# Token features of a language-model block: contiguous mask loads in four chunks, and the attention weights moved up in the queue

## What was changed

It replaces the eight padded mask copies by four plain ones. Ids and masks of four sequences go together, each as one contiguous run of 512 values to all 128 partitions; VectorE multiplies the masks by `keep` (1 below the 28 ids' rows, 0 in the spare ones) into a padded tile of four sequences, `mask_p`, now of floats, whose two border columns GpSimd zeroes once. The chunks of `features` are four of four sequences and run behind the start and passes 0, 1 and 2; `ternary_weights` and `weight_sums` move from pass 1 to pass 2. On SP, `wq_s` and `wv_s` stand behind the first chunk; chunks 2 and 3 stand ahead of `w1_s` and `w2_s`.

```diff
-CHUNKS = ((0, 2), (2, 2), (4, 4), (8, 4), (12, 4))
-CHUNK_OF = (0, 1, 2, 2, 3, 3, 4, 4)
+CHUNK = 4
...
-        mask_p = sb("mask_p", [128, B, T + 2], I32)
+        mask_b = sb("mask_b", [128, B, T], I32)
+        mask_p = sb("mask_p", [128, 4, T + 2])
+        keep = sb("keep", [128, 1])
...
-            sp.dma_start(ids_b[:, 0:2, :], ids[0:2, :].partition_broadcast(128)).then_inc(ld_ids, 16)
-            sp.wait_ge(mzero_ok, 1)
-            for q in range(4):
-                sp.dma_start(mask_p[32 * q:32 * q + 29, 0:2, 1:T + 1], mask[0:2, :].partition_broadcast(29)
-                             ).then_inc(ld_ids, 16)
-            sp.dma_start(ids_b[:, 2:B, :], ids[2:B, :].partition_broadcast(128)).then_inc(ld_rest, 16)
-            sp.wait_ge(mzero_ok, 2)
-            for q in range(4):
-                sp.dma_start(mask_p[32 * q:32 * q + 29, 2:B, 1:T + 1], mask[2:B, :].partition_broadcast(29)
-                             ).then_inc(ld_rest, 16)
+            def load_tokens(n):
+                seqs = slice(n * CHUNK, (n + 1) * CHUNK)
+                for dst, src in ((ids_b, ids), (mask_b, mask)):
+                    sp.dma_start(dst[:, seqs, :].rearrange("p b t -> p (b t)"),
+                                 src[seqs, :].rearrange("b t -> (b t)").partition_broadcast(128)
+                                 ).then_inc(ld_ids[n], 16)
+
+            load_tokens(0)
             sp.dma_start(wq_s[:, :, :], wqT.rearrange("(k p) n -> p k n", p=128)).then_inc(ld_att, 16)
             sp.dma_start(wv_s[:, :, :], wvT.rearrange("(k p) n -> p k n", p=128)).then_inc(ld_att, 16)
+            load_tokens(1)
             sp.dma_start(vw_b[:, :], vw.partition_broadcast(128)).then_inc(ld_small, 16)
...
             def load_ffn():
+                load_tokens(2)
+                load_tokens(3)
...
-            nc.gpsimd.memset(mask_p[:, 0:2, :], 0).then_inc(mzero_ok, 1)
...
+            nc.gpsimd.memset(mask_p[:, :, 0:1], 0.0)
+            nc.gpsimd.memset(mask_p[:, :, T + 1:T + 2], 0.0)
...
-            nc.gpsimd.memset(mask_p[:, 2:B, :], 0).then_inc(mzero_ok, 1)
...
-                if i == 1:
+                if i == 2:
                     weight_sums()
...
-                wait(pe, f_ok, CHUNK_OF[g] + 1)
+                wait(pe, f_ok, g * U // CHUNK + 1)
...
+            nc.vector.tensor_scalar(keep[:, :], rowv[:, :], float(V), None, ALU.is_lt)
...
                 if n == 0:
-                    dve.wait_ge(ld_ids, 80)
-                if n == 1:
-                    dve.wait_ge(ld_rest, 80)
+                    dve.wait_ge(sel_c, 2)
+                dve.wait_ge(ld_ids[n], 32)
+                nc.vector.tensor_scalar(mask_p[:, :, 1:T + 1], mask_b[:, seqs, :], keep[:, :], None, ALU.mult
+                                        ).then_inc(f_c, 1)
...
                 if i == 0:
                     take_tables()
                     features(1)
+                if i == 1:
                     features(2)
-                if i == 1:
                     features(3)
-                    features(4)
+                if i == 2:
                     ternary_weights()
```

More of the change, by code:

```diff
@@ L201, in lm_tower_kernel @@
         h8_f = h8[:, :, :].rearrange("p j t -> p (j t)")
-        ld_ids, ld_rest, ld_pf, ld_emb, ld_tab, ld_ln, ld_qw, ld_att, ld_w1, ld_w2, ld_small = (sem(n) for n in (
-            "ld_ids", "ld_rest", "ld_pf", "ld_emb", "ld_tab", "ld_ln", "ld_qw", "ld_att", "ld_w1", "ld_w2", "ld_small"))
-        zero_ok, mzero_ok, pool_c, row_c, dve_c = (sem(n) for n in ("zero_ok", "mzero_ok", "pool_c", "row_c", "dve_c"))
+        ld_ids = [sem(f"ld_ids{n}") for n in range(B // CHUNK)]
+        ld_pf, ld_emb, ld_tab, ld_ln, ld_qw, ld_att, ld_w1, ld_w2, ld_small = (sem(n) for n in (
+            "ld_pf", "ld_emb", "ld_tab", "ld_ln", "ld_qw", "ld_att", "ld_w1", "ld_w2", "ld_small"))
+        zero_ok, pool_c, row_c, dve_c = (sem(n) for n in ("zero_ok", "pool_c", "row_c", "dve_c"))
         sel_c, const_ok = sem("sel_c"), sem("const_ok")
@@ L860, in features @@
             def features(n):
-                s, m = CHUNKS[n]
-                seqs = slice(s, s + m)
+                seqs = slice(n * CHUNK, (n + 1) * CHUNK)
                 if n == 0:
-                    dve.wait_ge(ld_ids, 80)
-                if n == 1:
-                    dve.wait_ge(ld_rest, 80)
-                nc.vector.scalar_tensor_tensor(out=wlen[:, 0:m, :], in0=mask_p[:, seqs, 0:T], scalar=po[:, :],
-                                               in1=mask_p[:, seqs, 1:T + 1], op0=ALU.mult, op1=ALU.add
-                                               ).then_inc(f_c, 1)
@@ new lines, in features @@
+                dve.wait_ge(ld_ids[n], 32)
+                nc.vector.tensor_scalar(mask_p[:, :, 1:T + 1], mask_b[:, seqs, :], keep[:, :], None, ALU.mult
+                                        ).then_inc(f_c, 1)
+                nc.vector.tensor_scalar(onehot[:, :, :], ids_b[:, seqs, :], rowv[:, :], spare[:, :],
+                                        ALU.is_equal, ALU.max).then_inc(f_c, 1)
+                dve.wait_ge(f_c, 6 * n + 1)
+                nc.vector.scalar_tensor_tensor(out=wlen[:, :, :], in0=mask_p[:, :, 0:T], scalar=po[:, :],
+                                               in1=mask_p[:, :, 1:T + 1], op0=ALU.mult, op1=ALU.add
+                                               ).then_inc(f_c, 1)
@@ new lines, in features @@
+                dve.wait_ge(f_c, 6 * n + 3)
+                nc.vector.scalar_tensor_tensor(out=wlen[:, :, :], in0=mask_p[:, :, 2:T + 2], scalar=po[:, :],
+                                               in1=wlen[:, :, :], op0=ALU.mult, op1=ALU.add).then_inc(f_c, 1)
+                dve.wait_ge(f_c, 6 * n + 4)
+                nc.vector.scalar_tensor_tensor(out=hits[:, :, 1:T + 1], in0=wlen[:, :, :], scalar=floor[:, :],
+                                               in1=onehot[:, :, :], op0=ALU.max, op1=ALU.mult).then_inc(f_c, 1)
@@ L882, in features @@
+                dve.wait_ge(f_c, 6 * n + 5)
+                part = feat[:, n * CHUNK * T:(n + 1) * CHUNK * T].rearrange("p (b t) -> p b t", b=CHUNK)
+                nc.vector.scalar_tensor_tensor(out=part, in0=hits[:, :, 0:T], scalar=pc[:, :],
+                                               in1=hits[:, :, 1:T + 1], op0=ALU.mult, op1=ALU.add
                                                ).then_inc(f_c, 1)
-                dve.wait_ge(f_c, 5 * n + 5)
-                nc.vector.scalar_tensor_tensor(out=part, in0=hits[:, 0:m, 2:T + 2], scalar=pc[:, :],
+                dve.wait_ge(f_c, 6 * n + 6)
@@ L885, in features @@
+                nc.vector.scalar_tensor_tensor(out=part, in0=hits[:, :, 2:T + 2], scalar=pc[:, :],
                                                in1=part, op0=ALU.mult, op1=ALU.add).then_inc(f_ok, 1)
```

## The computation

```python
token_embeds = emb[input_ids]                      # 28 ids, 256 wide
base_pca = pca_lookup[input_ids]                   # 28 ids, 20 wide
masked = base_pca * mask_f[..., None]
wsum = windowed sum of masked over t-1, t, t+1     # inside the sequence
lengths = maximum(windowed sum of mask_f, 1.0)
cont = (wsum / lengths) @ proj_w + proj_b
fused = concatenate([token_embeds, cont]) @ fus_w + fus_b
h = layernorm(fused) * ln_g + ln_b
h = h + attention(layernorm(h), Wq, Wv, ...)       # 16 heads, causal, linear
h = h + ffn(layernorm(h), w1, conv, w2)            # ternary weights, 256 -> 1024 -> 256
```

## Where the time went without the edit

| | us |
|---|---|
| median of 3 runs | 336.42 |
| lowest, highest | 331.52, 338.84 |
| the profiled execution's own time | 334.21 |
| its span, first to last instruction | 332.5 |
| mean granted TensorE clock | 0.76 of full |
| busy in the span: PE, DVE, ACT, POOL | 202.2, 209.0, 146.7, 109.0 |

### Profiler output for the unedited kernel

How to read it: one execution, slowest core, us unless ns; L and a number is a source line. 1 busy time by engine, 2 the same in 40 slices (tenths; PEclk the granted TensorE clock), 3 DMA queues, 4 the chain that set the end, 5 groups by cost and what they waited for, 6 DMA issues and landing times.

```text
span 332.5 us, 4869 instructions
## 1 busy us (share of the span) xinstructions
PE 202.2 (61%) x1456; PEld 148.7 (45%) x1456; DVE 209.0 (63%) x556; ACT 146.7 (44%) x282; POOL 109.0 (33%) x225
## 2 busy tenths in 40 slices
PE   2250000728803978879869959967958968557544
PEld 0120000515603756668547647656736747334322
DVE  2440000281797381684996995897996898887771
ACT  1000000004500332685776676577577476585811
POOL 9100000164101414428337336337333243441400
PEclk9985555675765885976986995997996995858855
DMA  5200004601010102112012112113212204001000
GB/s 139 87 19 20 19 19 120 229 0 32 7 25 2 32 19 47 36 32 49 17 34 52 45 35 43 56 25 41 63 36 39 58 21 44 33 16 48 2 32 32
DMA packets 30403, 14.13 MB, mean 43 GB/s; under 512 B 15528, under 2 KB 29994, under 8 KB 30378
## 3 DMA queue, kind: packets, MB, share of 16 engines
q1 hardware_dynamic: 28888, 13.18, 16.8%
q10 hardware_dynamic: 1490, 0.65, 0.7%
HBM read 5.41 MB, written 2.10 MB: 23 GB/s over the span
## 4 chain that ended last, share of the span: by engine, by line
DVE 29%; PE 28%; SPq 23%; issue 9%; DMA 5%; ACT 3%; DVEq 1%; POOL 0%; ACTq 0%
SPq L262 11%; PE PO L748 7%; PE PA L685 5%; SPq L304 5%; SPq L264 3%; PE PY L789 3%; DMA feat<-sd 3%; SPq L281 3%; PE PS L707 3%; PE PO L742 2%; PE PH L763 2%; DVE mx L1130 2%; DVE hid L1123 2%; DMA wv_s<-in_wvT_dram 2%; DVE ST L1065 2%
## 5 line engine op out<-in xcount | busy, mean ns | idle before, releaser
L434 POOL TENSOR_TENSOR hid<-hid,tap 128x508 f32<-128x508 f32 x32 | 40.9, 1280 | 35.8 <-DVE hid L1123 35.8
L763 PE MATMUL PH<-xsT,w1q 128*128 128x256 f16 x256 | 42.4, 294 | 16.1 <-DVE hid L1123 16.1
L535 ACT ACTIVATE hid<-PH,cb_s,cw_x 128x256 f32<-128x256 f32 x64 | 36.0, 562 | 24.3 <-PE PH L763 24.2
L730 PE MATMUL PS<-QP,KM 128*128 128x256 f32 x128 | 36.1, 414 | 6.3 <-DVE ST L1065 4.0
L763 PEld LDWEIGHTS PH<-xsT,w1q 128*128 128x128 f16 x256 | 23.6, 103 | 32.9 <-issue 26.1
L748 PE MATMUL PO<-VD,ST 128*64 128x32 f32 x512 | 35.6, 265 | 0.0
L1123 DVE SCALAR_TENSOR_TENSOR hid<-PH,cw_x,hid 128x254 f32<-128x254 f32 x64 | 30.0, 473 | 8.6 <-ACT tap L538 8.4
L748 PEld LDWEIGHTS PO<-VD,ST 128*64 128x64 f32 x512 | 33.9, 186 | 0.0
L364 POOL TENSOR_SCALAR v<-tn 128x2 f32<-128x2 f32 x8 | 2.3, 293 | 90.2 <-DVE tn L982 90.2
L1130 DVE TENSOR_REDUCE mx<-w_s 128x256 f32<-128x1024 f32 x16 | 30.8, 1926 | 0.4 <-ACT w_s L544 0.4
L730 PEld LDWEIGHTS PS<-QP,KM 128*128 128x128 f32 x128 | 23.9, 204 | 15.4 <-issue 12.7
(11 more groups left out here) (184 smaller groups left out, 414.5 us busy)
## 6 DMA issues: line engine op xcount, KB each, us to landing
QP<-QT SPq DMA_DIRECT2D x32, 64.0 KB, 2.1
VD<-Vn SPq DMA_DIRECT2D x32, 64.0 KB, 2.1
out_dram<-y SPq DMA_DIRECT2D x8, 256.0 KB, 2.2
w_s<-in_w1T_dram SPq DMA_DIRECT2D x1, 1024.0 KB, 6.7
w_s<-in_w2T_dram SPq DMA_DIRECT2D x1, 1024.0 KB, 9.2
ids_b<-in_ids_dram SPq DMA_DIRECT2D x1, 896.0 KB
mask_p<-in_mask_dram SPq DMA_DIRECT2D x4, 203.0 KB
fusw_s<-in_fusw_dram ACTq DMA_DIRECT2D x2, 256.0 KB, 3.9
```

Of the source, the lines that this page charges most:

```text
L434: nc.gpsimd.tensor_tensor(part, part, tap[:, c % 2, :, :, 0:T - 1], ALU.add).then_inc(tap0_ok, 1)
L535: nc.scalar.activation(hid[:, j, :, :].rearrange("p u t -> p (u t)"), hidps(j), ACT.Identity, bias=cb_s[:, j:j + 1], scale=cw_x[:, j, 1:2])
L730: ins = nc.tensor.matmul(PS[k][:, b * 256:(b + 1) * 256], KM[g % 2][:, (k * U + u) * 2 + b, :, :].rearrange("p r m -> p (r m)"), QP[g % 2] ...
L763: ins = nc.tensor.matmul(hidps(j), w1q[:, k, j * 128:(j + 1) * 128], part[:, s, :, k, :], start=(n == 0), stop=(n == 2 * KC - 1))
```

## Timing with the edit

Faster: a run takes 12.0% less time than it did.

| | before | after |
|---|---|---|
| median, us | 336.1 | 294.59 (4 runs, 292.89 to 296.35) |
| the profiled execution | 334.21 | 293.94 |
| its span | 332.5 | 292.2 |
| mean granted clock | 0.760 | 0.784 |

The ratio is 0.8805, with a 95% interval of 0.8695 to 0.8916. The forecast was 294.0.

What follows compares the result with a forecast made beforehand. Mask copies at 19 GB/s were taken to hold SP's queue, leaving PE waiting for `wv_s`. Terms -38.1 - 1.5 - 9.2 + 7.8 = -41.0 us gave 293.2 from the profiled run, 295.4 from the median; forecast 294.0, range 287 to 301.

Steps and rivals of the forecast that it cites:

- The mask copies are the hole, 38.1 us.: Start: slow mask copies delay `wv_s`; `table_k_q` (L632) moves from 59.52 to 21.4 us, term -38.1 us.
- Chunk 0 lands at 6.5 us, `features(0)` takes 4.6, L605 starts at 12.0.: Start: DVE done at 11.1 us, and PE's L605 2.75 us earlier than before.
- The rival of ScalarE's loads as the bound: Start: ACT's tables share engines with SP's loads, L605 starts at 17; costs 5 us, 298 us total, chance 0.13.
- Fills read nothing and cost nothing.: Start: GpSimd's fills beside `features(0)` do not block DVE; if they did, 0.37 us.
- Pass 0, -1.5 us.: Pass 0: `features(1)` of 4.6, `gram(1)` and `prod` take 5.25 us instead of 6.73.
- Pass 1, -9.2: Pass 1: only `features(2)` remains, so `keys_queries(1)` comes at 98.5 instead of 107.73 us.
- pass 2, +7.8: Pass 2: `features(3)` and `ternary_weights` make DVE need 14.8 us where SP's 7.0 ruled.
- They end before DVE is through `features(3)`: Pass 2: the `weight_sums` work of ACT and PE is covered by DVE's `features(3)`, at no cost.
- The same distances afterwards.: After `keys_queries(2)`: the distances stay as before, a change of 0 us.
- one of the signs of being wrong: Signs listed: long SPq link, L632 later than 27, mask instruction far over 0.75 us, or longer pass after the third.
- The clock rival: Passes 0 and 1: shorter pauses keep PE at 2.4 GHz, up to 7 us go, 287 us; chance 0.10.

Runs made afterwards that it cites:

- e7: Changed kernel with the `projb_x` copy ahead of `features(0)` on VectorE; 295.33 us (293.95 to 296.02).
- e3: Changed kernel with `wq_s` and `wv_s` issued behind all four chunks of tokens; 297.15 us, ratio 0.8817.
- e6: Changed kernel with `weight_sums` of ScalarE and TensorE back in pass 1, `ternary_weights` staying in pass 2; 294.6 us (293.18 to 295.2).
- e5: Changed kernel with `features(3)` at the end of pass 2, ahead of `ternary_weights`; 295.5 us (291.01 to 295.82).
- e1: Kernel before with `wq_s` and `wv_s` issued ahead of ids and masks of the other 14 sequences; 333.54 us in one run, before at 334.68.

## Looking back

### Why the prediction was right

The time was right to 0.6 us. That closeness is luck as well as arithmetic, since the same kernel measured again gave 297.79. Point by point:

- *The mask copies are the hole, 38.1 us.* Right; it measured 37.6, and the run with 32 partitions shows the cause by itself. The order of the queue, which the change also moves, is not needed for it.
- *Chunk 0 lands at 6.5 us, `features(0)` takes 4.6, L605 starts at 12.0.* Measured 7.7, 4.9 and 12.9. The landing was 1.2 us too early (within its bounds); e7 shows that even a prompt chunk 0 would have found the tables only at 12.7. The rival of ScalarE's loads as the bound was there in small: the tables let L608 start at 12.7, 0.7 us after the forecast's 12.0, instead of at 17.
- *Fills read nothing and cost nothing.* Wrong for the mask instruction. The prediction looked only at instructions with two tensors from SBUF; the mask instruction of `features(0)` has one, and took 0.61 us beside the fill of `VD` in the changed kernel and 1.29 in e3, against 0.48 behind it. The `wlen` instructions started at 8.77 or later, behind the last fill, and say nothing of it.
- *Pass 0, -1.5 us.* -1.8. I had `gram(1)` wait for `features(1)`; with chunks of four it needs chunk 0 only, and ran beside it (PE's L670 at 30.7 us).
- *Pass 1, -9.2, and pass 2, +7.8.* Wrong, both by the misreading, which is the step that failed: `features(3)` was put at the end of pass 2. With both chunks in pass 1 the same rows give 4.97 + 4.61 + 3.72 = 13.3 us from `Vn` to `keys_queries(1)`, and 13.4 was measured. In pass 2 they give 5.58 + 0.5 + 3.72 = 9.8; 12.1 was measured. The missing 2.2 us are a wait that I had called covered: without `features(3)` ahead of it DVE reaches the ternary weights before ScalarE's sums are made (77.71 against 79.89), and e6 takes that wait away. "They end before DVE is through `features(3)`" holds in e5, where `features(3)` does stand ahead, and has nothing to stand on in the changed kernel. The errors nearly cancel, -1.4 forecast for both passes against +0.6 measured, since work that only moves keeps its price; the forecast of the total owes something to this. e5, which is the kernel I had reckoned, has the two distances from `Vn` to 0.1 us and the two terms to 0.3 (-9.5 and +7.9).
- *The same distances afterwards.* In the sum nearly: 1.5 us less in the profiled run. Pass by pass no: `keys_queries(6)` to `keys_queries(7)` took 26.9 us, 24.5 before, which was one of the signs of being wrong. e1 lost 6 us in these passes, and e5 and e6 their small gains. The clock rival was placed in passes 0 and 1. It did not come there: from `table_k_q` to `keys_queries(0)` the granted clock was 0.50, and L710, before's L707, took 1.88 us in pass 0 and 1.00 in pass 1 as it had before. Where pass lengths and clock do move together is in the passes behind, below.

### What to carry to other kernels

When a broadcast or a copy crawls at a sixteenth of the DMA rate, look at the number of partitions before its order or its rows: three more partitions in each copy were worth 34 us here. Read a change's placement from the loop as it stands after the edit; moved work keeps its price, and only a place where its engine stood idle takes it for little, which was worth 10 us. One swap of two steps in a DMA queue brought the median down by 14 more, of which the path itself shows 7 to 9. Compare kernels by milestones near the edit as well as by the total, since the passes behind can hide two to five microseconds.

### What was not expected of the hardware

- Behind copies that run on one engine, the issue of a DMA itself becomes long: 10.8 to 14.2 us on SP, where the issues of the changed kernel's loads took 0.4 to 1.2. 10.83 us is what one such copy of 203 KB takes at 19 GB/s. The issue is over long before what is queued has moved; in e1 the mask copy issued last landed 25.4 us after its issue began and 14.6 after it was over.
- A VectorE instruction with one tensor from SBUF can be held up by a GpSimd fill that runs beside it: the mask instruction took 1.29 us beside the fill of `VD` in e3 and 0.48 behind it in e6.
- Pass lengths go with the granted clock, and the clock differs from run to run with no edit near. The pass from `keys_queries(5)` to `keys_queries(6)` took 25.8 us at 0.90 in the kernel before and 29.3 at 0.73 in e1, above; here are the changed kernel's and e5's:

```profile
162.80:188.00 25.20, 20.16 (x178) 15.57 (x178) 21.73 (x60) 18.54 (x37) 12.07 (x27) 0.91 0.19 43
```

```profile
162.20:188.50 26.30, 22.35 (x176) 17.42 (x176) 21.28 (x58) 16.76 (x34) 11.30 (x25) 0.82 0.18 41
```

What decides the clock of a pass, no run here tells. The mean over the whole span does not order the runs: the changed kernel took 293.94 us at 0.784 and 295.23 at 0.833.
